# Graph network, edge scores: a wait for gathered rows ahead of POOL's scatters

## Chip, cores and metric

The kernel runs on one core of a Trainium2 chip. The metric is the device time of one execution in microseconds; the median of three runs of the kernel before is given, with the lowest and the highest. Engines are called PE (matrix), DVE (vector), ACT (scalar), POOL (GpSimd) and SP (the queue that issues plain DMAs).

## What is computed

Four graph layers follow each other on 50000 nodes of 128 features and 50000 edges, each with a residual and a layer norm. The change lies in the last one, an attention over edges, cut here to its scores and the softmax by source:

```python
q = (node_features @ Wq.T + bq).reshape(N, H, D)
k = (node_features @ Wk.T + bk).reshape(N, H, D)
v = (node_features @ Wv.T + bv).reshape(N, H, D)
scores = jnp.sum(q[src] * k[dest], axis=-1) / jnp.sqrt(jnp.float32(D))
scores = scores + attention_mask
seg_max = jax.ops.segment_max(scores, src, num_segments=N)
ex = jnp.exp(scores - seg_max[src])
seg_sum = jax.ops.segment_sum(ex, src, num_segments=N)
weights = ex / seg_sum[src]
```

H is 8 heads of 16, src and dest are the two ends of an edge.

## The kernel before

The edges are cut into 392 tiles of 128 and worked on in 98 groups of four tiles (Q = 4, GROUPS = 98). The whole program is a row of stages with a barrier between them: an edge network (`edge_mlp`), six sums over neighbours (`aggregate`), projections and norms, the edge scores (`edge_scores`, line 1671), the softmax by source, and the last projection. Rows of the node table are fetched by index with indirect DMAs, and only POOL issues those.

In `edge_scores` the five engines run loops of their own and meet at semaphores:

- POOL, for group g, gathers the node rows of the four source tiles into `xs` and those of the four target tiles into `xd` (line 1763, eight indirect DMAs, semaphores `src0` to `src3` and `dst0` to `dst3` by buffer g mod 4), and then scatters the finished lines of group g - 3 to the table `by_source` (line 1774, four indirect DMAs). The scatter waits for `placed` and `scored` (lines 1770 and 1771), the gather for `turned` of four groups earlier, when its buffer is free (line 1750). The order is written out in `body` (line 1777): the gather with lag 0, the scatter with lag 3. The loop is unrolled by eight groups.
- PE turns the gathered rows (`turn`, lines 1802 and 1803, after the rows of a group have landed, semaphore `turned`), multiplies them with the weights, and looks up each edge's place in the order by source.
- ACT copies the turned source rows (line 1878) and the products, DVE the turned target rows (line 1937). DVE finds the places (`placed`, line 1986), makes the scores (`scored`, line 1950) and the one-hot rows of the next group (lines 1958 and 1959).
- SP loads source indices (line 1722) and stores the values (line 1727), one plain DMA of each per group.

Of the kernel before, what the change touches and what calls it, by code (L numbers as in the profile page):

```python
# [20 lines left out]
Q = 4  # L21
# [37 lines left out]
def phase(nc, name, sem_names):  # L59

    return {s: nc.alloc_semaphore(f"{name}_{s}") for s in sem_names}
# [545 lines left out]
DEEP = 4  # L607
TWICE = 2 * DEEP
# [3 lines left out]
def rounds(eng, body, lag=0, whole_numbers=2, deep=DEEP, last=0):  # L612

    whole = GROUPS // deep - last
    for g in range(whole_numbers * deep):
        body(g // deep, g % deep)
    with eng.Fori(whole_numbers, whole) as i:  # L617
        for u in range(deep):
            body(i, u)
    for g in range(whole * deep, GROUPS + lag):  # L620
        body(g // deep, g % deep)


def before_by(i, u, lag, deep=DEEP):

    back = -((u - lag) // deep)
    return (i - back if back > 0 else i + -back if back < 0 else i), u - lag + back * deep


def live(i, u, deep=DEEP):  # L630

    return not isinstance(i, int) or 0 <= i * deep + u < GROUPS


def after(i, u, n, deep=DEEP):

    return not isinstance(i, int) or i * deep + u >= n
# [1033 lines left out]
def edge_scores(nc, k, ins, x3, values, by_source):  # L1671
# [3 lines left out]
    sm = phase(nc, "score", ["mask", "w", "spread", "rows", "pass_pool", "turned", "copied_src", "copied_dst", "product", "kept",  # L1675
                             "multiplied", "reduced", "scored",
                             "constants", "c", "begun", "hot", "leant", "copied_lo", "rounded", "rest", "looked", "selected", "ranked", "placed", "moved", "counted"] + [f"{s}{u}" for s in ("src", "dst", "stored", "scattered", "line_of") for u in range(DEEP)])
    with ExitStack() as ctx:
# [31 lines left out]
        with nc.Block() as block:  # L1710
            @block.sync
            def _(sp):
                sp.dma_start(w_qv[:, 0:C], ins["L3_gnn_Wq"]).then_inc(sm["w"], 16)
                sp.dma_start(w_qv[:, C:2 * C], ins["L3_gnn_Wv"]).then_inc(sm["w"], 16)
                sp.dma_start(w_k[:, :], ins["L3_gnn_Wk"]).then_inc(sm["w"], 16)
                sp.dma_start(mask[:, :, :], ins["mask"].rearrange("p (t h) -> p t h", h=HEADS)).then_inc(sm["mask"], 16)

                def load_sources(i, u):
                    g = i * DEEP + u
                    if after(i, u, DEEP):  # L1720
                        sp.wait_ge(sm["ranked"], g - (DEEP - 1))
                    sp.dma_start(src_row[:, u, :], ins["src_rows"][:, ds(g * (Q * P), Q * P)].to_broadcast([P, Q * P])).then_inc(sm[f"line_of{u}"], 16)

                def store(i, u):
                    g = i * DEEP + u
                    sp.wait_ge(sm["kept"], g + 1)
                    sp.dma_start(rows_of(values, g), v_out[:, u, :, :]).then_inc(sm[f"stored{u}"], 16)

                def body(i, u):
                    for lag, step in ((0, load_sources), (3, store)):  # L1730
                        if live(*before_by(i, u, lag)):
                            step(*before_by(i, u, lag))

                rounds(sp, body, 3)
                for u in range(DEEP):
                    sp.wait_ge(sm[f"stored{u}"], 16 * len(range(u, GROUPS, DEEP)))

            @block.gpsimd
            def _(pool):
                def copy_rows(g, half, which, groups):  # L1740
                    of = k.src_row if which == 0 else k.dst_row
                    nc.gpsimd.tensor_copy(rows[:, half, which, 0:groups * Q], of[:, ds(g * Q, groups * Q)]).then_inc(sm["rows"], 1)

                def gather(i, u):
                    g, b, times = i * TWICE + u, u % DEEP, i * 2 + u // DEEP
                    half, at = u // DEEP, u % DEEP * Q
                    if at == 0:
                        pool.wait_ge(sm["rows"], times * 2 + 2)
                    if after(i, u, DEEP, TWICE):
                        pool.wait_ge(sm["turned"], g - (DEEP - 1))  # L1750
                    if at == 0 or after(i, u, DEEP, TWICE):
                        pool.sem_inc(sm["pass_pool"], 1)
                    to_copy = 0
                    if u % DEEP == 2:
                        to_copy = DEEP if not isinstance(i, int) else max(0, min(DEEP, GROUPS - (g + 2)))
                        if to_copy and after(i, u, DEEP - 1, TWICE):
                            was, place = before_by(i, u, DEEP - 1, TWICE)
                            pool.wait_ge(sm[f"src{place % DEEP}"], (was * 2 + place // DEEP) * (16 * Q) + 16 * Q)
                            pool.wait_ge(sm[f"dst{place % DEEP}"], (was * 2 + place // DEEP) * (16 * Q) + 16 * Q)
                            pool.sem_inc(sm["pass_pool"], 1)  # L1760
                    for which, to, sem in ((0, xs, "src"), (1, xd, "dst")):
                        for q in range(Q):
                            pool.indirect_dma_start(to[:, b, q, :], None, x3[:, :], bass.IndirectOffsetOnAxis(  # L1763
                                ap=rows[:, half, which, at + q:at + q + 1], axis=0)).then_inc(sm[f"{sem}{b}"], 16)
                            if q == 1 and to_copy:
                                copy_rows(g + 2, 1 - half, which, to_copy)

                def scatter(i, u):
                    g, b = i * TWICE + u, u % DEEP
                    pool.wait_ge(sm["placed"], g + 1)  # L1770
                    pool.wait_ge(sm["scored"], g + 1)
                    pool.sem_inc(sm["pass_pool"], 1)
                    for q in range(Q):
                        pool.indirect_dma_start(by_source[:, :], bass.IndirectOffsetOnAxis(ap=places[:, b, q:q + 1], axis=0),  # L1774
                                                line[:, b, q, :], None).then_inc(sm[f"scattered{b}"], 16)

                def body(i, u):
                    for lag, step in ((0, gather), (3, scatter)):
                        if live(*before_by(i, u, lag, TWICE), TWICE):
                            step(*before_by(i, u, lag, TWICE))  # L1780

                copy_rows(0, 0, 0, DEEP)
                copy_rows(0, 0, 1, DEEP)
                rounds(pool, body, 3, deep=TWICE, last=1)
                for u in range(DEEP):
                    pool.wait_ge(sm[f"scattered{u}"], 16 * Q * len(range(u, GROUPS, DEEP)))
# [451 lines left out]
```

## Time and profile before

| | us |
|---|---|
| median of 3 runs | 6836.5 |
| lowest, highest | 6830.35, 6838.76 |
| span of the profiled execution, first to last instruction | 8108.8 |
| the stretch of the edge scores in it | 4913.7 to 7101.5 |

The profiled execution was recorded instruction by instruction and is longer than the timed runs; what lies around its span is not listed, so the span stands for its own time. Busy times are of that execution. The span and the times of the runs are to be kept apart: a length in the trace can't be taken as the same length in a timed run.

### The profile page before, as it was taken

How to read it: one execution, taken by the hardware profiler on the slowest of the kernel's cores; microseconds unless marked ns; L12 is line 12 of the kernel's file. 1: busy time of each engine (PE TensorE's matmuls, PEld its weight loads, DVE VectorE, ACT ScalarE, POOL GpSimd, SP SyncE). 2: the span in 40 equal slices, each digit the busy share in tenths (PEclk: the TensorE clock that was granted, in tenths of full speed). 3: DMA queues.
4: the chain of work that ended last, by engine and by line, in shares of the span. 5: the costliest groups of instructions: out<-in, count | busy, mean ns of one | idle time of the engine just before them, and what ended most of it. 6: DMA issues, size and time to landing. Idle time of an engine off the chain costs nothing. (4 is left out here: it accounts for less than half of the span.)

```text
span 8108.8 us, 130531 instructions
## 1 busy us (share of the span) xinstructions
PE 4744.2 (59%) x26165; PEld 3751.7 (46%) x26166; DVE 4205.1 (52%) x13751; ACT 2487.9 (31%) x6182; POOL 4263.8 (53%) x4642
## 2 busy tenths in 40 slices
PE   4666666688688654468676574444444444416557
PEld 2454555577577554357554453223232332315445
DVE  4666666365255346435375485444444444465438
ACT  1455555356420331142042192111111111102129
POOL 6666660035645566566566644555455545427740
PEclk7777778998799765678787596666666666657669
DMA  1222224678598678657554293111111111113348
GB/s 47 65 65 64 65 62 143 215 283 319 172 313 278 200 225 281 204 180 246 154 170 130 84 311 96 50 50 48 46 50 45 51 48 50 43 50 109 86 130 293
DMA packets 616838, 1119.27 MB, mean 138 GB/s; under 512 B 124786, under 2 KB 133392, under 8 KB 616336
## 3 DMA queue, kind: packets, MB, share of 16 engines
q1 hardware_dynamic: 299984, 547.66, 20.4%
q10 hardware_dynamic: 183456, 334.05, 12.1%
q0 software_dynamic: 133280, 236.29, 11.4%
q8 instruction: 37, 0.61, 0.0%
q14 instruction: 81, 0.66, 0.0%
HBM read 675.98 MB, written 441.55 MB: 138 GB/s over the span
## 5 line engine op out<-in xcount | busy, mean ns | idle before, releaser
L520 PE MATMUL agg_bank<-agg_msgs,agg_onehot 128*128 x7840 | 1417.0, 339 | 822.9 <-DVE agg_onehot L465 439.0
L520 PEld LDWEIGHTS agg_bank<-agg_msgs,agg_onehot 128*128 128x128 f32 x7840 | 1249.3, 242 | 1021.2 <-issue 1017.1
L465 DVE TENSOR_TENSOR agg_onehot<-iota,rel 128x512 f32<-128x512 f32 x1176 | 809.9, 689 | 1002.7 <-PE agg_bank L520 337.7
L383 POOL DMA_INDIRECT agg_msgs<-near,agg_rows x784 | 793.9, 1013 | 514.0 <-PE agg_bank L520 234.2
L383 POOL DMA_INDIRECT agg_msgs<-y,agg_rows x784 | 803.1, 1024 | 426.8 <-issue 212.7
L1774 POOL DMA_INDIRECT by_source<-score_line,score_places x392 | 393.5, 1004 | 803.2 <-issue 803.2
L1823 PE MATMUL score_look<-score_rounded,score_loT 128*128 128x392 bf16 x392 | 178.0, 454 | 752.8 <-DVE score_rest L1965 350.5
L1454 POOL DMA_INDIRECT mlp_xs<-in_x,mlp_rows x392 | 406.6, 1037 | 259.9 <-issue 128.7
L564 ACT ACTIVATE agg_kept<-agg_bank 128x512 f32<-128x512 f32 x294 | 175.5, 597 | 1158.3 <-PE agg_bank L520 766.1
L380 POOL DMA_INDIRECT agg_weight<-weights,agg_rows x392 | 415.4, 1060 | 170.9 <-issue 103.7
L562 ACT ACTIVATE agg_kept<-agg_bank,inv_root 128x128 f32<-128x128 f32 x784 | 226.8, 367 | 890.2 <-PE agg_bank L520 619.7
L520 PE MATMUL agg_bank<-agg_weighted,agg_onehot 128*128 x1568 | 316.8, 372 | 283.3 <-DVE agg_onehot L465 146.4
L1454 POOL DMA_INDIRECT mlp_xd<-in_x,mlp_rows x392 | 386.6, 986 | 116.1 <-issue 115.9
L1823 PEld LDWEIGHTS score_look<-score_rounded,score_loT 128*128 128x128 bf16 x392 | 47.4, 121 | 855.6 <-issue 799.3
L1763 POOL DMA_INDIRECT score_xs<-x,score_rows x392 | 378.1, 965 | 116.6 <-issue 115.7
L1763 POOL DMA_INDIRECT score_xd<-x,score_rows x392 | 371.1, 947 | 116.1 <-issue 116.1
L520 PEld LDWEIGHTS agg_bank<-agg_weighted,agg_onehot 128*128 128x128 f32 x1568 | 279.8, 270 | 320.9 <-issue 320.4
L1937 DVE COPY score_xdT<-score_pDst 128x512 f32<-128x512 f32 x98 | 66.8, 681 | 687.4 <-DMA l2b_s<-sums 667.9
L1976 DVE CUSTOM_DVE_ANT_0 score_look_sink<-score_look,score_hot_hi 128x392 f32<-128x392 f32 x392 | 222.0, 566 | 369.9 <-PE score_look L1824 243.7
L1057 POOL TENSOR_SCALAR l_o<-l_z,l_rstd,l_shift 128x128 f32<-128x128 f32 x196 | 85.6, 439 | 620.2 <-DMA l_z<-sums 493.9
L1838 PE MATMUL score_pQV<-score_w_qv,score_xsT 128*128 128x256 f32 x784 | 332.4, 518 | 0.0
L1812 PE MATMUL score_pLo<-score_ident_b,score_hot_lo 128*128 128x128 bf16 x392 | 57.4, 298 | 448.6 <-issue 228.8
(355 smaller groups left out, 11925.7 us busy)
## 6 DMA issues: line engine op xcount, KB each, us to landing
sums<-agg_kept ACTq DMA_DIRECT2D x490, 256.0 KB
agg_first<-start ACTq DMA_DIRECT2D x196, 256.0 KB
agg_first<-y ACTq DMA_DIRECT2D x196, 256.0 KB
messages<-mlp_m SPq DMA_DIRECT2D x98, 256.0 KB
agg_first<-in_x ACTq DMA_DIRECT2D x98, 256.0 KB
agg_msgs<-messages SPq DMA_DIRECT2D x98, 256.0 KB
l_z<-sums SPq DMA_DIRECT2D x98, 256.0 KB
x<-l_o POOLq DMA_DIRECT2D x98, 256.0 KB
```

What stands on the lines that cost most here:

```text
L380: pool.indirect_dma_start(weight[:, j, :], None, weights[:, :], bass.IndirectOffsetOnAxis(ap=rows[:, third, j:j + 1], axis=0)).then_inc(sm ...
L383: pool.indirect_dma_start(msgs[:, j, :], None, table[:, :], bass.IndirectOffsetOnAxis(ap=rows[:, third, j:j + 1], axis=0)).then_inc(sm[f"g ...
L465: nc.vector.tensor_tensor(onehot[:, j, :, :], k.iota[:, 0:P].unsqueeze(1).to_broadcast([P, Q, P]), k.rel[:, ds(i * (4 * Q) + j * Q, Q)].un ...
L520: t.matmul(bank[:, column[q], :], onehot[:, j, q, :], messages[:, slot[q], :], start=False, stop=True, skip_group_check=True)\
L562: last = a.activation(kept[:, u, q, :], bank[:, u * Q + q, :], ACT.Relu if floor else ACT.Copy, scale=scale[:, ds(g * Q + q, 1)])
L564: last = a.activation(kept[:, u, :, :], bank[:, u * Q:(u + 1) * Q, :], ACT.Copy)
L1454: pool.indirect_dma_start(to[:, b, q, :], None, x[:, :], bass.IndirectOffsetOnAxis(ap=rows[:, half, which, at + q:at + q + 1], axis=0)).th ...
L1763: pool.indirect_dma_start(to[:, b, q, :], None, x3[:, :], bass.IndirectOffsetOnAxis(ap=rows[:, half, which, at + q:at + q + 1], axis=0)).t ...
L1774: pool.indirect_dma_start(by_source[:, :], bass.IndirectOffsetOnAxis(ap=places[:, b, q:q + 1], axis=0), line[:, b, q, :], None).then_inc(s ...
L1823: t.matmul(look[:, 0:NT], loT[:, u % 2, q, :], rounded[:, :], start=True, stop=False)
L1838: t.matmul(pQV[:, q, :], xsT[:, u % 2, q, :], w_qv[:, :], start=False, stop=True, skip_group_check=True)
L1976: v.tensor_tensor_reduce(out=look_sink[:, q, :], in0=look[:, 0:NT], in1=hot_hi[:, u % 2, q, :], scale=1.0, scalar=0.0, op0=ALU.mult, op1=A ...
```

## The change

The scatter of group g - 3 gets a third condition when group g was gathered ahead of it: all four target gathers of group g have to have landed (their semaphore `dst` of g's buffer). The target rows are issued after the source rows of the same group. For the last three groups, which have no gather ahead of them, the condition is left out.

```diff
-                def scatter(i, u):
+                def scatter(i, u, landed):
                     g, b = i * TWICE + u, u % DEEP
                     pool.wait_ge(sm["placed"], g + 1)
                     pool.wait_ge(sm["scored"], g + 1)
+                    if landed is not None:
+                        was, place = landed
+                        pool.wait_ge(sm[f"dst{place % DEEP}"], (was * 2 + place // DEEP) * (16 * Q) + 16 * Q)
                     pool.sem_inc(sm["pass_pool"], 1)
...
                 def body(i, u):
-                    for lag, step in ((0, gather), (3, scatter)):
-                        if live(*before_by(i, u, lag, TWICE), TWICE):
-                            step(*before_by(i, u, lag, TWICE))
+                    if live(i, u, TWICE):
+                        gather(i, u)
+                    if live(*before_by(i, u, 3, TWICE), TWICE):
+                        scatter(*before_by(i, u, 3, TWICE), (i, u) if live(i, u, TWICE) else None)
```

The order of POOL's instructions for one group early in the stage, before the change (semaphores are reused between stages and stand under the name of their first user: `mlp_tallied` is `placed`, `mlp_moments1` is `scored`, `setup_dve` is `turned`, `setup_loaded` is `rows`):

```order
L1774 DMA by_source<-score_line,score_places 50176x16 [waits mlp_tallied,mlp_moments1]
L1774 DMA by_source<-score_line,score_places 50176x16 x3
L1763 DMA score_xs<-x,score_rows 128x128 [waits setup_dve]
L1763 DMA score_xs<-x,score_rows 128x128 x3
L1763 DMA score_xd<-x,score_rows 128x128 x4
L1774 DMA by_source<-score_line,score_places 50176x16 [waits mlp_tallied,mlp_moments1]
L1774 DMA by_source<-score_line,score_places 50176x16 x3
```

The same place with the change (`mlp_tables_pe`, `mlp_src2`, `mlp_src3` and `mlp_src4` are `dst0` to `dst3`):

```order
L1777 DMA by_source<-score_line,score_places 50176x16 [waits mlp_tables_pe,mlp_tallied,mlp_moments1]
L1777 DMA by_source<-score_line,score_places 50176x16 x3
L1763 DMA score_xs<-x,score_rows 128x128 [waits setup_dve]
L1763 DMA score_xs<-x,score_rows 128x128 x3
L1763 DMA score_xd<-x,score_rows 128x128 x4
L1777 DMA by_source<-score_line,score_places 50176x16 [waits mlp_src2,mlp_tallied,mlp_moments1]
L1777 DMA by_source<-score_line,score_places 50176x16 x3
```

The issues and their order are the same; the first of each four scatters waits for one semaphore more, that of the gathers which stand right ahead of it. On the other engines nothing moved.

## Rows read from the trace of the kernel before

**Rows 1.** The page: its head and the busy times of the engines.
```profile
span 8108.8 us, 130531 instructions
...
PE 4744.2 (59%) x26165; PEld 3751.7 (46%) x26166; DVE 4205.1 (52%) x13751; ACT 2487.9 (31%) x6182; POOL 4263.8 (53%) x4642
```

**Rows 2.** Busy times of the engines in the stretch of the edge scores.
```profile
core 0: us, PE busy (x) PEld busy (x) DVE busy (x) ACT busy (x) POOL busy (x), PEclk, DMA share, GB/s
...
4913.70:7101.50 2187.80, 963.96 (x4215) 656.71 (x4215) 955.97 (x3245) 262.31 (x490) 1152.51 (x1224) 0.65 0.17 49
```

**Rows 3.** POOL's indirect DMAs by line: count, busy and mean, idle before.
```profile
L383 POOL DMA_INDIRECT agg_msgs<-y,agg_rows x784 | 803.1, 1024 | 426.8 <-issue 212.7 <-PE agg_bank L520 155.7 <-DMA l1n_z<-sums 31.8
L383 POOL DMA_INDIRECT agg_msgs<-near,agg_rows x784 | 793.9, 1013 | 514.0 <-PE agg_bank L520 234.2 <-issue 202.2 <-DMA l1p_own<-x 37.5
L380 POOL DMA_INDIRECT agg_weight<-weights,agg_rows x392 | 415.4, 1060 | 170.9 <-issue 103.7 <-DMA x<-l2b_o 42.4 <-PE agg_bank L520 24.8
L1454 POOL DMA_INDIRECT mlp_xs<-in_x,mlp_rows x392 | 406.6, 1037 | 259.9 <-issue 128.7 <-remote 99.5 <-PE mlp_pDst L1476 30.8
L1774 POOL DMA_INDIRECT by_source<-score_line,score_places x392 | 393.5, 1004 | 803.2 <-issue 803.2
L1454 POOL DMA_INDIRECT mlp_xd<-in_x,mlp_rows x392 | 386.6, 986 | 116.1 <-issue 115.9 <-POOL mlp_rows L1430 0.2
L1763 POOL DMA_INDIRECT score_xs<-x,score_rows x392 | 378.1, 965 | 116.6 <-issue 115.7 <-POOL score_rows L1742 0.9
L1763 POOL DMA_INDIRECT score_xd<-x,score_rows x392 | 371.1, 947 | 116.1 <-issue 116.1
```

**Rows 4.** POOL's timeline over one pair of groups: start, us, idle before.
```profile
5608.82 1.17 POOL L1774 DMA_INDIRECT by_source<-score_line,score_places  x1 [15.65 <-issue]
...
5638.67 0.94 POOL L1763 DMA_INDIRECT score_xd<-x,score_rows  x1 [0.30 <-issue]
5654.20 1.16 POOL L1774 DMA_INDIRECT by_source<-score_line,score_places  x1 [14.59 <-issue]
5655.66 0.98 POOL L1774 DMA_INDIRECT by_source<-score_line,score_places  x1 [0.30 <-issue]
...
5669.63 1.00 POOL L1774 DMA_INDIRECT by_source<-score_line,score_places  x1 [0.31 <-issue]
```

**Rows 5.** PE's timeline: the first transposes of two groups, the last of the second.
```profile
5605.47 0.27 PE L1802 MATMUL score_pSrc<-ident,score_xs 128*128 128x128 f32 x1
...
5619.23 0.27 PE L1802 MATMUL score_pSrc<-ident,score_xs 128*128 128x128 f32 x1
...
5619.99 0.27 PE L1803 MATMUL score_pDst<-ident,score_xd 128*128 128x128 f32 x1
```

**Rows 6.** ACT's timeline: its copies of these two groups' transposes.
```profile
5606.54 0.60 ACT L1878 ACTIVATE score_xsT<-score_pSrc 128x512 f32<-128x512 f32 x1
...
5640.70 0.60 ACT L1878 ACTIVATE score_xsT<-score_pSrc 128x512 f32<-128x512 f32 x1 [17.71 <-DMA l2b_s<-sums]
```

**Rows 7.** DVE's timeline: end of one group's scores, then one whole group.
```profile
5653.19 0.19 DVE L1950 SCALAR_TENSOR_TENSOR score_line<-score_dots,score_mask 128x32 f32<-128x32 f32 x1
...
5655.51 0.67 DVE L1937 COPY score_xdT<-score_pDst 128x512 f32<-128x512 f32 x1
...
5668.96 0.56 DVE L1959 TENSOR_SCALAR score_hot_hi<-iota,src_hi 128x392 bf16<-128x392 f32 x1
```

**Rows 8.** DMA traffic from 5636 to 5646 us, 40 slices, busy tenths.
```profile
DMA  0270003410006100071000000000000000000000
```

**Rows 9.** POOL's timeline: the last gather of another group.
```profile
5204.32 0.95 POOL L1763 DMA_INDIRECT score_xd<-x,score_rows  x1 [0.30 <-issue]
```

**Rows 10.** DMA traffic from 5203 to 5213 us, 40 slices, busy tenths.
```profile
DMA  0430003619954490795310000000100001000010
```

## Prediction

> **What bounds the kernel now.** I began with the page's first lines, because the profiled execution is not the kernel of the times: its span is 8108.8 us [rows 1], the timed runs have a median of 6836.5 us, 1272.3 us less. Busy shares say little, no engine is over 59% [rows 1]. The stage of the change, the edge scores, is the stretch from 4913.7 to 7101.5 us, 2187.8 us with POOL busy for 1152.5, more than PE's 964.0 and DVE's 956.0 [rows 2].
>
> Next come the groups of POOL's instructions. The eight groups of indirect DMAs hold 2 x 784 + 6 x 392 = 3920 issues; they are busy for 3948.3 us in sum, and 2523.6 us of idle time stand before them [rows 3]. An issue follows the last one after 0.30 us where nothing holds it [rows 4], so 3920 x 0.30 = 1176 us of the idle time is ordinary spacing and 1347.6 us is time in which POOL was held. In the scores it is 803.2 - 392 x 0.30 = 685.6 us, all ahead of the scatters [rows 3].
>
> The timeline of POOL shows where. In one pair of groups its first scatter starts at 5608.82 and that of the next pair at 5654.20: 45.4 us, of which 14.59 is one idle stretch; the other 30.8 us are 24 issues, 15.4 us a group [rows 4]. The scatter after that stretch waits for `scored`, the one at 5669.63 doesn't wait (0.31).
>
> Why is `scored` late? PE's transposes of one group begin at 5605.47, and ACT's copy of them starts at 5606.54; those of the next group are recorded at 5619.23 to 5620.26, and ACT's copy of them starts only at 5640.70, after 17.71 us of waiting [rows 5, 6]. PE's work lies in the record 20 us before its result is seen by others, every second group. POOL's last gather of the pair ends at 5639.61 [rows 4], one microsecond before the result appears.
>
> Two readings fit. Either PE is truly held while POOL issues, or the profiled execution alone has this hold. The subtraction speaks for the second: the timed runs are 1272.3 us shorter, and all the time in which POOL was held is 1347.6 us. If the difference is that time, 75 us of it are left in the timed run for all stages together. I therefore take it that in the timed runs **POOL's issuing bounds the scores**: 12 x 1.27 = 15.25 us a group (a scatter takes 0.97 to 1.00, a gather 0.95 [rows 3, 4]), against a chain of PE, ACT and DVE that needs 14.0 us a group: DVE copies the targets at 5655.51 and is through with the last one-hot of the next group at 5668.96 + 0.56 [rows 7].
>
> **The change part by part.** It adds one condition to the wait ahead of each of 95 scatters (group g of 0 to 94, with group g + 3 gathered just ahead); the last three have no gather and no new condition. No instruction moves, no DMA is added, and the listing of POOL's order shows the same 12 issues a group.
>
> What the wait costs. Before, the four scatters are queued while the gathers still run, and the first starts 0.30 us after the last gather. Now POOL has to see the last row land.
> - Landing: the last gather's record ends at 5638.67 + 0.94 = 5639.61; its DMA traffic is over in the slice that ends at 5640.75 (slices of 0.25 us) [rows 4, 8]: 1.14 us.
> - Starting again: DVE's last `scored` operation ends at 5653.19 + 0.19 = 5653.38 and POOL's scatter starts at 5654.20 [rows 4, 7]: 0.82 us.
> - The first scatter after a stop takes 1.16 us, the next 0.98 [rows 4]: 0.18 us.
> - Saved: the usual gap of 0.30 us.
>
> 1.14 + 0.82 + 0.18 - 0.30 = **1.84 us a group, 95 x 1.84 = 175 us**. Queued behind the waiting scatter are the four scatters and then the gathers of the next group, and PE's transposes wait for those; so where POOL is the bound, the 175 us lie on the path. The group goes from 15.25 to 17.1 us, and the chain of 14.0 us stays hidden under it. Nothing else is late: the scatter's lines are written three groups ahead.
>
> Bounds of the price. Below, a landing as early as the end of the gather's record: 0.82 + 0.18 - 0.30 = 0.70 us, 66 us. Above, a landing amid SP's transfers: a gather's record ends at 5204.32 + 0.95 = 5205.27 and traffic goes on to 5208.25, 2.98 us [rows 9, 10], which makes 3.68 us. Whether SP's two transfers a group meet the last gather is a matter of phase; for the top of the range I take every third group, (2 x 1.84 + 3.68) / 3 = 2.45 us, 233 us. For the value I take 1.84, the quiet row, because traffic stands still between POOL's issues there.
>
> The sum: against the profiled execution's own span it would be 8108.8 + 175 = 8284 where nothing absorbs it, but that span holds 685.6 us of POOL held in this stage, and every second added wait falls into such a stretch and costs nothing. So I add it to the median instead: 6836.5 + 175 = **7011 us**, slower by 2.6%.
>
> The Trainium skill, DMA: Bandwidth & Descriptors, section Anatomy of one DMA, gives a DMA of POOL a fixed 2.0 us plus its bytes by 436 GB/s, and puts most of the fixed part behind the last byte, in the confirmation of the write; an estimate for the 64 KB of one gather is 2.15 us. Counted from the record's end, by that page, the landing would be 2.15 instead of 1.14 and the sum 271 us, 7107 us; the traffic in the rows ends 2.08 us after the record's start, so no run here yet shows how long after the traffic the semaphore moves.
>
> **The rivals.**
> - *The wait is covered.* In the timed runs POOL has idle time in the scores already. For the whole cover it needs 1.84 us a group: an issue spacing of 1.02 instead of 1.27 us would do it, since the chain of 14.0 us would then lead (12 x 1.02 = 12.2 us). Against it: the subtraction leaves 75 us in all stages, 0.8 us a group if all of it lay here. For it: the profiled execution may slow POOL's issues too. Time: 6836 us, chance 0.10. The same time comes out if the condition were always met already; but the rows it waits for are those issued immediately before, so that can't be so where POOL runs without a stop.
> - *PE is held by POOL's issuing in the timed runs too, and the pause sets it free.* Place: the transposes recorded at 5619.23, whose result comes a microsecond after POOL stops [rows 4 to 6]. A stop of POOL in every group would then let PE report every group, and a pair would take 2 x 17.1 = 34.2 instead of 45.4 us, 11.2 x 48 = 538 us less if the timed stage were the profiled one. It decides from the point where more than 175 us of held time is left in the timed scores. With half of the 685.6 left, 343 - 175 = 168 us faster: 6669 us. Against it stands the subtraction; for it, the end of the hold with POOL's burst. Chance 0.14.
> - *The landing is later than the quiet row.* Every last gather meets SP's transfers or its semaphore comes that late: 3.68 x 95 = 350 us, 7186 us. Against it: the traffic is over after 1.14 us where SP is still. The rule of the Trainium skill told above would do the same in part (7107 us). Chance 0.06.
>
> **How the numbers follow.** My forecast has 0.70, the rivals 0.10, 0.14 and 0.06. The range must leave out no more than 0.20: it leaves out the faster case and the late landing, and reaches from the covered case, 6836 less a little for the spread of the times (6830.35 to 6838.76), so 6832, to 6836.5 + 233 = 7070. The forecast's own range is 6903 (the price of 0.70) to 7070. A measurement of this kernel tells 0.2%, 14 us, from no change. Faster 0.14, same 0.10, slower 0.70 + 0.06 = 0.76.
>
> **What the changed profile would show.** Each of 95 first scatters has an idle stretch of at least 1.5 us before it; none of them follows a gather after 0.30. Where PE isn't held, the stretch is 1.8 to 2.2 us. The stages before and after keep their lengths. If the hold is the profiled execution's own, the span of the scores there may even shrink with POOL's new stops while the timed runs get longer; the two must not be taken for each other. Wrong would be: a timed run within 14 us of 6836.5 (POOL isn't the bound), one below it (PE's hold is in the timed runs), or stops of 3 us and more (the landing is mis-sized).

## The result and the profile after

| | us |
|---|---|
| before, median of 4 runs (lowest to highest) | 6837.63 (6830.35 to 6840.51) |
| with the change, median of 4 runs (lowest to highest) | 7058.22 (7052.29 to 7065.12) |
| ratio, 95% interval | 1.0323 (1.0311 to 1.0336) |
| span of the profiled execution with the change | 7054.1 |

The kernel is slower by 220.6 us, that is 2.32 us for each of the 95 added waits. The page's first lines answer to [rows 1]:

```profile
span 7054.1 us, 130635 instructions
...
PE 4684.6 (66%) x26165; PEld 3719.1 (53%) x26166; DVE 4222.4 (60%) x13751; ACT 2481.2 (35%) x6182; POOL 4282.5 (61%) x4642
```

This span agrees with the timed runs of its kernel, and that of [rows 1] did not. The difference of the two spans, 8108.8 - 7054.1, would make the change 1054.7 us faster, so the profile before has to be replaced by another one of the same kernel. Run e1 below gives it, with a span of 6839.3 us. The stage of the scores, from POOL's first gather to the end of its last scatter, stands as follows in the two, busy times of a stretch with the columns of [rows 2]. First the change:

```profile
4363.60:6103.00 1739.40, 1050.26 (x4215) 736.35 (x4215) 967.41 (x3245) 251.58 (x490) 1174.97 (x1224) 0.69 0.22 62
```

Then the kernel before, recorded again:

```profile
4358.20:5886.30 1528.10, 1032.57 (x4215) 716.76 (x4215) 970.98 (x3245) 253.59 (x490) 1170.29 (x1224) 0.72 0.26 71
```

The stage starts 5 us apart in both and is 211.3 us longer with the change; the engines' busy times differ by 20 us at most. The time is therefore idle time, and POOL's groups say whose. With the change (count | busy, mean ns | idle before, and what ended it):

```profile
L1763 POOL DMA_INDIRECT score_xs<-x,score_rows x392 | 400.2, 1021 | 116.6 <-issue 115.7 <-POOL score_rows L1742 0.9
L1777 POOL DMA_INDIRECT by_source<-score_line,score_places x392 | 384.8, 982 | 332.4 <-DMA score_xd<-x,score_rows 235.1 <-issue 79.0 <-PE score_pDst L1807 18.3
L1763 POOL DMA_INDIRECT score_xd<-x,score_rows x392 | 377.1, 962 | 116.1 <-issue 116.1
```

The kernel before in e1:

```profile
L1763 POOL DMA_INDIRECT score_xd<-x,score_rows x392 | 390.0, 995 | 116.1 <-issue 116.1
L1774 POOL DMA_INDIRECT by_source<-score_line,score_places x392 | 388.7, 992 | 125.7 <-issue 119.6 <-DVE score_line L1950 5.8 <-DVE score_places L1986 0.3
L1763 POOL DMA_INDIRECT score_xs<-x,score_rows x392 | 380.8, 971 | 116.6 <-issue 110.3 <-PE score_pDst L1803 5.5 <-POOL score_rows L1742 0.9
```

The idle time ahead of the scatters went from 125.7 to 332.4 us, which is 206.7 us of the 211.3, or 2.18 us a stop. Of the 332.4 us, 235.1 are ended by a DMA into `score_xd`, the target rows that the added condition names; the list of waits (us in total, times, longest us) counts 94 of them:

```profile
POOL by_source L1777 <- DMA score_xd<-x,score_rows: 235.1, 94, 3.5
```

The timeline of POOL shows single stops. In e1 the first scatter follows the last gather like any other issue:

```profile
4708.73 0.95 POOL L1763 DMA_INDIRECT score_xd<-x,score_rows  x1 [0.30 <-issue]
4709.98 1.00 POOL L1774 DMA_INDIRECT by_source<-score_line,score_places  x1 [0.31 <-issue]
...
4725.99 1.01 POOL L1774 DMA_INDIRECT by_source<-score_line,score_places  x1 [0.30 <-issue]
...
4741.58 1.00 POOL L1774 DMA_INDIRECT by_source<-score_line,score_places  x1 [0.30 <-issue]
```

With the change it doesn't:

```profile
4901.67 0.94 POOL L1763 DMA_INDIRECT score_xd<-x,score_rows  x1 [0.31 <-issue]
4905.05 1.00 POOL L1777 DMA_INDIRECT by_source<-score_line,score_places  x1 [2.44 <-DMA score_xd<-x,score_rows]
4906.35 0.98 POOL L1777 DMA_INDIRECT by_source<-score_line,score_places  x1 [0.30 <-issue]
...
4922.54 1.00 POOL L1777 DMA_INDIRECT by_source<-score_line,score_places  x1 [2.37 <-DMA score_xd<-x,score_rows]
...
4940.05 1.00 POOL L1777 DMA_INDIRECT by_source<-score_line,score_places  x1 [2.48 <-DMA score_xd<-x,score_rows]
```

A group takes 16.0 and 15.6 us before, 17.5 and 17.5 with the change. For the first of these stops the traffic from 4900 to 4910 us, 40 slices of 0.25 us, reads:

```profile
DMA  5439993052000710000000000010000100000000
```

The burst at 4903.25 is the last gather's rows; it is over by 4903.75, in slices of 0.1 us by 4903.8. The records of POOL's sequencer (POOLq), by source line, give the moment when the added wait, line 1774 of the changed kernel, has passed (least, median and longest duration in ns, then the first and the last start):

```profile
L1774 POOLq EVENT_SEMAPHORE  x1: 17/17/17, 4904.2 to 4904.2; - x1
```

So the stop of 2.44 us has three parts: 1.2 us from the end of the last gather's record (4902.61) to the end of its traffic (1.14 in the coarser slices), some 0.4 us until the wait passes (4904.2), and some 0.85 us until the scatter starts. Over all 95 stops the idle stretch is 2.26 to 3.49 us long, with a median of 2.45.

### The profile page after: what moved, and what is told of

Read it like the earlier page. It is cut to its first block and busy times, and to the rows that moved or that the text cites. A ratio compares the mean times of both kernels' runs of the same rounds, so it can differ in the third digit from the quotient of the medians.

```text
span 7054.1 us, 130635 instructions
## 1 busy us (share of the span) xinstructions
PE 4684.6 (66%) x26165; PEld 3719.1 (53%) x26166; DVE 4222.4 (60%) x13751; ACT 2481.2 (35%) x6182; POOL 4282.5 (61%) x4642
## 5 line engine op out<-in xcount | busy, mean ns | idle before, releaser
L520 PE MATMUL agg_bank<-agg_msgs,agg_onehot 128*128 x7840 | 1342.8, 327 | 689.3 <-DVE agg_onehot L465 572.1
L520 PEld LDWEIGHTS agg_bank<-agg_msgs,agg_onehot 128*128 128x128 f32 x7840 | 1175.4, 231 | 892.0 <-issue 889.8
L1806 PE MATMUL score_pSrc<-ident,score_xs 128*128 128x128 f32 x392 | 165.3, 423 | 665.6 <-issue 500.2
L1777 POOL DMA_INDIRECT by_source<-score_line,score_places x392 | 384.8, 982 | 332.4 <-DMA score_xd<-x,score_rows 235.1
L1763 POOL DMA_INDIRECT score_xs<-x,score_rows x392 | 400.2, 1021 | 116.6 <-issue 115.7
L1806 PEld LDWEIGHTS score_pSrc<-ident,score_xs 128*128 128x128 f32 x392 | 84.7, 216 | 700.8 <-issue 700.7
L1882 ACT ACTIVATE score_xsT<-score_pSrc 128x512 f32<-128x512 f32 x98 | 58.5, 597 | 769.7 <-PE score_pDst L1807 769.7
L457 DVE TENSOR_TENSOR agg_weighted<-agg_msgs,agg_weight x196 | 135.9, 694 | 289.2 <-SPq L416 196.6
```

The source lines that it names most:

```text
L520: t.matmul(bank[:, column[q], :], onehot[:, j, q, :], messages[:, slot[q], :], start=False, stop=True, skip_group_check=True)\
L1806: t.transpose(pSrc[:, q, :], xs[:, u, q, :], k.ident[:, :])
```

## The experiments

**The kernel before, recorded again (e1).** Nothing is edited. It tells a hold of PE that belongs to the kernel from one that belongs to the first profiled execution.

> The kernel before, unchanged, profiled a second time. Theory (POOL's issuing bounds the timed scores, PE's hold belonged to that one profiled execution): span 6830 to 6850 us, the scores about 1739.4 - 95 x 2.2 = 1530 us long, no idle stretch over 3 us ahead of a scatter in the steady part, ACT's copy within 2 us of PE's last transpose in every group. Rival (PE is held by POOL's issuing in this kernel): a span near 8100 us again with stretches of 14 us, every second group.

It took 6840.98 us with a span of 6839.3, and the scores took 1528.1 us instead of the 2187.8 of [rows 2]. PE's transposes and ACT's copy of them, to be set beside [rows 5] and [rows 6]; PE first:

```profile
4713.32 0.42 PE L1803 MATMUL score_pDst<-ident,score_xd 128*128 128x128 f32 x1
```

ACT:

```profile
4713.77 0.60 ACT L1878 ACTIVATE score_xsT<-score_pSrc 128x512 f32<-128x512 f32 x1 [4.58 <-PE score_pDst L1803]
```

The copy starts when the last transpose ends, 4713.74, not 20 us later. So it is in all 98 groups here, where it follows within 0.12 us; in the first recording it came over 5 us late in 48 of them. The hold of every second group is the first recording's own.

**The same condition, met long before (e2).** The wait stays, but on the group that was gathered one earlier.

```diff
-                        scatter(*before_by(i, u, 3, TWICE), (i, u) if live(i, u, TWICE) else None)
+                        scatter(*before_by(i, u, 3, TWICE), before_by(i, u, 1, TWICE) if live(i, u, TWICE) else None)
```

> The same condition, but on the rows of the group gathered one earlier (two later than the group scattered), which landed a group ago: the same number of waits, all of them met. Theory (the stop costs, not the condition): 6837 us, within 14 us. Rival (the condition itself costs time on POOL, 2.2 us a group): 7058 us.

It took 6836.52 us, ratio 1.001 (1.0 to 1.0019) to the kernel before, and the stage 1522.5 us. The instruction costs nothing that can be measured; what costs is that the rows asked for are those just issued.

**The source rows instead of the target rows (e3).** They are issued four issues earlier.

```diff
-                        pool.wait_ge(sm[f"dst{place % DEEP}"], (was * 2 + place // DEEP) * (16 * Q) + 16 * Q)
+                        pool.wait_ge(sm[f"src{place % DEEP}"], (was * 2 + place // DEEP) * (16 * Q) + 16 * Q)
```

> The condition on the source rows of the same group instead of its target rows: they land about 1.5 us after the fourth gather, while the four target gathers (5 us) are still to be issued. Theory (what costs is that POOL's queue runs empty): 6837 us, within 14 us. Rival (any wait for rows of the same group costs its landing and a new start): 7058 us.

It took 6834.36 us, ratio 0.9998 (0.9989 to 1.0008). POOL's scatters have the idle time of ordinary spacing again:

```profile
L1777 POOL DMA_INDIRECT by_source<-score_line,score_places x392 | 387.6, 989 | 127.1 <-issue 126.8 <-DVE score_line L1954 0.3
```

Four issues of 1.25 us lie between the rows asked for and the wait, more than a stop lasts. The condition is then met when POOL comes to it, and the queue is never empty.

**Two stops a group (e4).** The change, and ahead of the target gathers a wait for the source rows just issued.

```diff
+                        if which == 1:
+                            pool.wait_ge(sm[f"src{b}"], times * (16 * Q) + 16 * Q)
+                            pool.sem_inc(sm["pass_pool"], 1)
```

> The change, and a second stop in each of the 98 groups: POOL issues the target gathers only when the source rows have landed. Theory (each stop costs the same 2.2 us where POOL is the bound): 7058 + 98 x 2.2 = 7274 us, 17.5 us a group becoming 19.7. Rival (the chain of 14.0 us a group, or SP's transfers, share the time of a stop): a second stop costs under 1.5 us, below 7205 us.

It took 7284.66 us, ratio 1.0667 (1.0649 to 1.0685), 450.05 us over the kernel before on its chip; the stage was 1966.8 us, 227.4 more than with one stop. The new idle time stands ahead of the target gathers:

```profile
L1780 POOL DMA_INDIRECT by_source<-score_line,score_places x392 | 384.6, 981 | 331.1 <-DMA score_xd<-x,score_rows 237.5 <-issue 75.0 <-PE score_pDst L1810 18.6
L1766 POOL DMA_INDIRECT score_xd<-x,score_rows x392 | 376.0, 959 | 347.5 <-DMA score_xs<-x,score_rows 244.6 <-issue 102.9
```

The second stop costs about as much as the first: 227.4 / 98 = 2.32 us a group against 211.3 / 95 = 2.22, both by the stage. Nothing absorbs either.

**A stop in every second group (e5).**

```diff
-                        scatter(*before_by(i, u, 3, TWICE), (i, u) if live(i, u, TWICE) else None)
+                        scatter(*before_by(i, u, 3, TWICE), (i, u) if live(i, u, TWICE) and u % 2 else None)
```

> The change in every second group only (48 of the 95 scatters wait). Theory (each stop is paid for itself, 220.6 / 95 = 2.32 us): 6836 + 48 x 2.32 = 6947 us. Rival (the idle time of a stop is made up by the next group, since PE, ACT and DVE need 14.0 us and POOL 15.6): within 14 us of 6836.

This missed. It took 6995.03 us, ratio 1.022 (1.0203 to 1.0237), and the stage 1685.7 us: 157.6 us for 48 stops, 3.28 each (3.10 by the time, 148.6 us over the kernel before on its chip). The trace shows stops that are longer, not other stops, first in the list of waits:

```profile
POOL by_source L1777 <- DMA score_xd<-x,score_rows: 169.7, 48, 4.4
```

POOL's timeline, at one of them:

```profile
4910.89 0.95 POOL L1763 DMA_INDIRECT score_xd<-x,score_rows  x1 [0.30 <-issue]
4915.60 1.00 POOL L1777 DMA_INDIRECT by_source<-score_line,score_places  x1 [3.77 <-DMA score_xd<-x,score_rows]
```

SP's queue there:

```profile
4910.07 0.35 SPq L1727 DMA_DIRECT2D values<-score_v_out  x1
4910.62 0.34 SPq L1722 DMA_DIRECT2D score_src_row<-in_src_rows  x1
```

And the traffic from 4906 to 4916 us:

```profile
DMA  7200008100072000710299899969524430000000
```

SP's two transfers of 256 KB are issued just ahead of the last gather. Traffic is then busy without a pause from 4910.75 to 4914.25, 2.41 us past the end of the gather's record (4911.84) instead of 1.14, and the scatter starts 1.35 us after it. With the change SP had issued its load at 4898.03, 4.6 us ahead of the end of the last gather's record. The reading "SP's transfers amid the last gather" was made after this run, so it needed one of its own (the last of this section).

**The wait between the first scatter and the second (e6).**

```diff
                     for q in range(Q):
+                        if q == 1 and landed is not None:
+                            was, place = landed
+                            pool.wait_ge(sm[f"dst{place % DEEP}"], (was * 2 + place // DEEP) * (16 * Q) + 16 * Q)
+                            pool.sem_inc(sm["pass_pool"], 1)
```

> The condition is put between the first and the second of a group's four scatters. Theory (the stop is counted from the last gather's issue, 2.45 us to the next start, and whatever POOL issues meanwhile covers it): the first scatter covers 0.30 + 0.98, the gap to the second is 2.45 - 1.28 = 1.17 instead of 0.30 us, 95 x 0.87 = 83 us, 6918 us. Rival (a wait for the landing costs its full 2.2 us wherever it stands behind the gathers): 7058 us.

It took 6973.64 us, ratio 1.0195 (1.0178 to 1.0212), and the stage 1657.6 us, 129.5 more than before: 1.36 us a group. The direction is that of the theory, since one issue put behind the gathers saves 0.86 us of 2.22, and the rival's full price did not come. The size is missed, 0.87 having been expected. POOL's timeline:

```profile
4915.96 1.00 POOL L1778 DMA_INDIRECT by_source<-score_line,score_places  x1 [0.30 <-issue]
4918.27 0.98 POOL L1778 DMA_INDIRECT by_source<-score_line,score_places  x1 [1.30 <-DMA score_xd<-x,score_rows]
```

Such a stop of 1.30 costs 1.00. The mean one is longer, 152.1 us over 95 = 1.60 by the list of waits, and the longest is 2.6. SP's load was issued at 4912.51 here, 3.15 us ahead of the end of the last gather's record (4915.66). In most groups it comes nearer, and the stop grows with it: a mean of 1.25 us where the load is 3.0 to 3.5 us ahead (12 stops), 1.62 at 2.0 to 2.5 us (43), 2.03 at 1.5 to 2.0 us (18). That SP's load makes the difference fits this and e8, but no run with the load moved in this kernel was made.

**One issue less (e7).** This run edits the kernel before: the fourth target gather is left out, the waits for these rows count three gathers, and the buffers are zeroed once. The fourth target tile of each group then holds zeros, so its scores are not those of the reference.

```diff
-                        for q in range(Q):
+                        for q in range(Q - which):
```

> The kernel before with the gather of each group's fourth target tile left out (its rows are zeros, set once), so POOL issues 11 instead of 12 indirect DMAs a group. Theory (POOL's issuing bounds the timed scores): 98 x 1.25 = 122 us less, 6714 us. Rival (the chain of PE, ACT and DVE bounds them): within 14 us of 6836.

It took 6707.98 us, ratio 0.9802 (0.9786 to 0.9819), and the stage 1395.8 us, 132.3 less, 1.35 us for each of 98 issues:

```profile
4357.30:5753.10 1395.80, 990.69 (x4214) 665.28 (x4214) 961.10 (x3235) 259.73 (x490) 1067.36 (x1126) 0.74 0.26 71
```

An issue taken from POOL, 1.25 to 1.30 us with its gap, comes off the stage in full, so POOL's issuing bounds the stage in the kernel before. It goes on bounding it at 14.2 us a group: POOL's 1067.36 us of busy time and a gap of 0.30 us for each of 1078 issues are 1390.8 of the 1395.8 us. In e1 the same account, 1170.29 us and 1176 gaps, gives 1523.1 of 1528.1.

**Every second stop, with SP's transfers after it (e8).** The kernel of the 48 long stops, and SP's store waits until the target rows of a group two further on have landed.

```diff
+                    was, place = before_by(i, u, -2)
+                    if live(was, place):
+                        sp.wait_ge(sm[f"dst{place}"], was * (16 * Q) + 16 * Q)
```

> The kernel of e5 (a stop in every second group), with SP's store held until the group two later has landed, so that SP's two transfers start after the stop's landing and not amid it. Theory (the stops of e5 were 3.5 instead of 2.45 us because SP's transfers met the last gather): the stops go back to 2.4 to 2.5 us, 48 x (2.45 - 0.30) = 103 us over the kernel before, ratio 1.015. Rival (a stop in every second group is dearer for another reason, POOL's longer run of 24 issues ahead of it): the ratio stays at 1.022.

It took 6944.1 us, ratio 1.0163 (1.0146 to 1.018), and the stage 1632.2 us: 104.1 us for 48 stops, 2.17 each instead of 3.28. POOL's timeline at one stop:

```profile
4899.67 1.00 POOL L1780 DMA_INDIRECT by_source<-score_line,score_places  x1 [2.31 <-DMA score_xd<-x,score_rows]
```

SP's queue there:

```profile
4899.07 0.35 SPq L1730 DMA_DIRECT2D values<-score_v_out  x1
4899.61 0.34 SPq L1722 DMA_DIRECT2D score_src_row<-in_src_rows  x1
```

SP now issues when the rows have landed, and the stop is again one of 2.3. Moving SP's transfers alone took 1.11 us off each of the 48 stops by the stage, and 0.81 by the times (109.8 us over the kernel before on its chip, against 148.6 in e5), so their meeting the last gather is the cause of the long stops.

No version that computes all the scores beat the kernel before; the two with a condition that is already met only equal it.

## Why the prediction held, and where its sum was short

- *POOL's issuing bounds the timed scores.* Right. In e1 the idle time ahead of the scatters is 125.7 us, 8.1 more than 392 x 0.30, where the first profile had 685.6 more [rows 3]. Over all stages POOL was held for 126.5 us there (1302.5 of idle time less 3920 x 0.30), where the subtraction left 75, and 112.1 of it stand before the gathers from `near`, outside the scores. Taking away one issue shortened the stage by 1.35 us a group (e7), and each stop lengthened it by its whole length (the change, e4). The rival that the wait is covered falls with this.
- *The hold of PE is the first recording's own.* Right. e1 and the profile with the change have none. The rival that the pause sets PE free falls with it: there was nothing to set free.
- *The added condition costs only because it empties POOL's queue.* Right. Met one group earlier (e2) or four issues earlier (e3) it costs nothing.
- *The price of a stop, 1.84 us.* The mechanism holds and the sum is short: measured 2.18 us of idle time a stop in the trace, 2.32 in the time, so 206.7 and 220.6 us for the 175. The term at fault is the landing of 1.14 us, as the prediction took it from the quiet row [rows 4, 8]. The traffic does end after 1.1 to 1.2 us. But the prediction let the semaphore move with the last byte; the wait passed some 0.4 us later. Starting again took 0.85, against 0.82 expected. The term of 0.18 for a longer first scatter wasn't there: it took 1.00 us, like the first scatter in e1, and the 1.16 of [rows 4] came with the first recording; by luck it made up for part of the 0.4 us that the sum lacked. So 1.2 + 0.4 + 0.85 - 0.30 = 2.15 us a stop, and 2.14 by the stop of 2.44. The idle stretch of 1.8 to 2.2 us that the changed profile was to show missed by the same term: none of the 95 is under 2.26.
- *The landing later than the quiet row.* As a rival it fell, its 7186 us being 128 us too long, because SP's transfers mostly kept clear of the last gather in this kernel: the load was issued 3 us or more ahead of the end of the gather's record at 92 of the 95 stops. Nothing in the prediction placed them there; it called this a matter of phase, so that part was luck. Its mechanism exists: where they met (e5) a stop was about 1 us longer than where they didn't (e8).
- *The rule on the confirmation.* The Trainium skill, DMA: Bandwidth & Descriptors, section Anatomy of one DMA, puts most of a fixed 2.0 us behind the last byte. The trace agrees in kind, as the wait passes after the traffic has ended, and not in size: it passes some 0.4 us after the traffic and 1.6 us after the record's end, where the prediction's estimate was 2.15, and the 7107 us that the rule gave are 49 us over the measured time.

What stays open: the 220.6 us of the time against 211.3 in the stage (the spans of the two executions differ by 214.8, so 3.5 us lie outside the stage and the rest in the choice of executions), whether SP's load alone makes e6 pay 1.36 us rather than 0.87, and what held PE in the first recording.

## What to carry to other kernels

A wait for what an engine's own queue has just issued costs the whole drain where that engine's issuing sets the pace, here 2.4 us instead of 0.30 from the end of the last issue to the next; the same wait for something four issues older cost nothing here. When a profile's span differs from the timed runs, have the same kernel recorded again before reading its waits, since such a hold can look like a dependency. And price a stop at the semaphore, not at the last byte, with an eye on which other queue's transfers are in flight at that moment.

## What the hardware showed unexpectedly

- One execution of the unchanged kernel took 8108.8 us in its profile and another 6839.3, at the same instructions. In the scores the first had PE's results seen 20 us after their records in every second group [rows 5, 6], and the second had them at once.
- From the end of traffic to POOL's next issue it took 1.30 us with the change and 1.35 in e5, at stops of 2.44 and 3.77 us: what varied was the traffic.
- Where two transfers of 256 KB on SP's queue were issued 0.8 and 0.3 us ahead of the last 64 KB gather, traffic ended 2.41 us after that gather's record instead of 1.14 (slices of 0.25 us); with the transfers moved away the stops were about 1 us shorter (e8).
